# Second spectral layer on stacked 64-row halves, with part of the rectifiers on DVE

**Trace summary.** How to read it: one execution, slowest core, us unless ns; L and a number is a source line. 1 busy time by engine, 2 the same in 40 slices (tenths; PEclk the granted TensorE clock), 3 DMA queues, 4 the chain that set the end, 5 groups by cost and what they waited for, 6 DMA issues and landing times.

```text
span 68.2 us, 1887 instructions
## 1 busy us (share of the span) xinstructions
PE 61.9 (91%) x772; PEld 49.6 (73%) x772; DVE 42.9 (63%) x125; ACT 33.4 (49%) x76; POOL 30.6 (45%) x39
## 2 busy tenths in 40 slices
PE   4999994999999999999799999999999859999940
PEld 4955883977779966986586859867687658999710
DVE  0097991699006859801574969658999870995640
ACT  0742663040036946839924770229740889733400
POOL 2034559999800063992699994212544400000000
PEclk9999999999999999999999999999999999999999
DMA  0789950000000000000000000000000000000054
GB/s 0 224 190 354 412 235 2 10 0 10 0 0 0 5 10 0 0 0 0 0 0 0 0 10 0 0 0 5 0 0 0 0 0 10 0 0 0 0 167 141
DMA packets 2410, 3.04 MB, mean 45 GB/s; under 512 B 345, under 2 KB 2010, under 8 KB 2402
## 3 DMA queue, kind: packets, MB, share of 16 engines
q1 hardware_dynamic: 2112, 2.78, 11.8%
q10 hardware_dynamic: 290, 0.14, 1.1%
HBM read 2.40 MB, written 0.52 MB: 43 GB/s over the span
## 4 chain that ended last, share of the span: by engine, by line
PE 76%; DVE 11%; issue 4%; ACT 3%; POOL 1%; POOLq 1%; DVEq 0%
PE bank L810 53%; PE bank L821 14%; PE bank L987 6%; DVE rs L701 3%; PE bank L897 2%; DVE mx L693 2%; PE bank L962 2%; ACT absd L483 1%; POOLq L170 1%; POOL rstd L432 1%; DVE u L740 1%; ACT it L495 1%; DVE wt L680 1%; DVE dist L672 1%; DVE fin L769 1%
## 5 line engine op out<-in xcount | busy, mean ns | idle before, releaser
L701 DVE RECIPROCAL rs<-bank 128x256 f32<-128x256 f32 x4 | 7.0, 1758 | 3.3 <-PE bank L987 3.2
L693 DVE TENSOR_REDUCE mx<-bank 128x8 f32<-128x512 f32 x8 | 5.1, 685 | 4.2 <-PE bank L810 4.2
L810 PE MATMUL bank<-ones 128*128 128x128 f32 x18 | 5.0, 437 | 1.0 <-POOL ones L353 1.0
L512 ACT ACTIVATE pt<-bank 128x512 f32<-128x512 f32 x8 | 4.3, 591 | 3.1 <-PE bank L810 3.0
L821 PEld LDWEIGHTS bank<-ew,xn 128*32 128x32 f32 x256 | 3.6, 143 | 2.7 <-DVE xn L621 1.4
L821 PE MATMUL bank<-qp,diag 128*32 128x196 f32 (+5 forms) x128 | 5.5, 330 | 0.0
L393 POOL TENSOR_TENSOR qlo<-qh,qhr 128x512 fp32r<-128x512 f32 x2 | 2.5, 1272 | 5.7 <-ACT qh L489 5.7
L359 POOL TENSOR_TENSOR rstd<-vareps,mhalf 128x2 f32<-128x2 f32 x4 | 2.8, 691 | 5.1 <-DVE vareps L612 5.1
L821 PE MATMUL bank<-ew,xn 128*32 128x32 f32 x256 | 4.2, 230 | 0.9 <-issue 0.9
L821 PEld LDWEIGHTS bank<-qp,diag 128*32 128x32 f32 x128 | 4.1, 110 | 1.2
L810 PEld LDWEIGHTS bank<-ones 128*128 128x128 f32 x18 | 3.9, 310 | 1.2 <-POOL ones L353 1.0
(11 more groups left out here) (148 smaller groups left out, 166.0 us busy)
## 6 DMA issues: line engine op xcount, KB each, us to landing
cs<-in_const SPq DMA_DIRECT2D x1, 604.5 KB, 6.5
lw<-in_late SPq DMA_DIRECT2D x1, 560.0 KB, 5.5
xt<-in_x_tok SPq DMA_DIRECT2D x4, 128.0 KB, 3.5
xc<-in_x_chan SPq DMA_DIRECT2D x1, 512.0 KB, 6.9
out_tiles<-fin SPq DMA_DIRECT2D x4, 128.0 KB, 1.8
ew<-in_early ACTq DMA_DIRECT2D x1, 91.5 KB, 2.9
tw<-in_taps ACTq DMA_DIRECT2D x1, 48.0 KB, 4.5
rr<-in_rows ACTq DMA_DIRECT2D x1, 1.5 KB
```

Of the source, the lines that this page charges most:

```text
L512: act.activation(pt[:, b % 2, 2 * a:2 * a + 2, :], ps_t[a][:].rearrange("p (i n) -> p i n", i=2), ACT.Exp).then_inc(s_exp, 1)
L693: dve.tensor_reduce(mx[:, b % 2, q], ps_s[q][:].rearrange("p (i n) -> p i n", n=KEYS), AX_X, ALU.max).then_inc(s_mx, 1)
L701: dve.reciprocal(rs[:, b % 2], av_bank[b % 2][:, 256:512]).then_inc(s_rs, 1)
L810: return pe.matmul(o, lhsT, rhs, start=start, stop=stop, skip_group_check=True)
```

**Starting point.**

| what | value |
|---|---|
| median of 2 runs | 70.21 us (70.08 to 70.33) |
| the profiled execution | 70.01 us, span 68.2 us |
| PE busy | 61.9 us (91%) |
| PE weight loads | 49.6 us (73%) |
| DVE busy | 42.9 us (63%) |
| ACT busy | 33.4 us (49%) |
| chain that ended last | PE 76%, DVE 11%, issue 4%, ACT 3% |
| granted clock | 0.999 |

**Computes.**

```python
def _dht2d(x):
    y = jnp.einsum('bhwc,cd->bhwd', x, _cas(C))
    return jnp.einsum('vw,bhwd->bhvd', _cas(W), y)
...
xh = _dht2d(x).reshape(B, H, W, nb, bs)          # nb = 8 blocks of bs = 16
xn = jnp.roll(jnp.flip(xh, axis=(1, 2)), shift=(1, 1), axis=(1, 2))
w1a, w1b = (w1[0] + w1[1], w1[0] - w1[1])
o1k = relu(0.5 * (xh @ w1a + xn @ w1b) + b1[0])  # block-diagonal products
o1n = relu(0.5 * (xn @ w1a + xh @ w1b) + b1[1])
w2a, w2b = (w2[0] + w2[1], w2[0] - w2[1])
o2k = 0.5 * (o1k @ w2a + o1n @ w2b) + b2[0]
o2n = 0.5 * (o1n @ w2a + o2k @ w2b) + b2[1]
y = o2k + o2n
y = jnp.sign(y) * relu(jnp.abs(y) - 0.01)
out = _dht2d(y) / (W * C) + x
```

**Patch.** Both rectified halves are stored in one tensor o1 of 128 rows: for the low 64 output channels (h = 0), rows 0 to 63 hold the rectified k half and rows 64 to 127 the n half of the same channels; for the high 64 channels the two are swapped. Since the weights are block-diagonal in blocks of 16, a product over these 128 rows gives 64 output channels, and the two products write to different halves of the PSUM partitions. pm now has three parts (plus, minus, plus), so that the partner order is a shifted window of it. ACT makes the two quarters that stay on their rows, DVE the two that change rows, in place on its list right after pm. layer2 waits for both. The folded weights are made as six 64-wide products in place of three, and the copy of them is 384 columns wide, before 512.

```diff
@@ -85,7 +85,7 @@
 
 
 VECTORS = ["ln_g", "ln_b", "dw_b", "bq", "bv", "mq_b", "mk_b", "mv_b", "b2n", "mo_b", "b1k", "b1n",
-           "b2k", "pw0", "pw1"]
+           "b1s", "b2k", "pw0", "pw1"]
 VEC = {n: i for i, n in enumerate(VECTORS)}
 PH, CG = R * R, P // (R * R)
 SHIFTS = [(a, b) for a in (0, -1, 1, -2) for b in (0, -1, 1, -2)]
@@ -217,7 +217,7 @@
         ab = sb("ab", [C, 4, 16])
         abd = sb("abd", [C, 4, 8, 16])
         m1 = sb("m1", [C, C])
-        fl = sb("fl", [C, 4, C])
+        fl = sb("fl", [C, 3, C])
         ob = sb("ob", [C, 1])
         ksb = sb("ksb", [C, B, KEYS])
         mlp_row = sb("mlp_row", [P, C])
@@ -243,9 +243,8 @@
         x1 = sb("x1", [P, TILES, C])
         ct = sb("ct", [C, 2, 2, 2, 2 * SUMS])
         rd = sb("rd", [C, 2, 2, 2, SUMS])
-        pm = sb("pm", [C, 2, 2, 2, P])
-        o1k = sb("o1k", [C, 2, 2, 2, P])
-        o1n = sb("o1n", [C, 2, 2, 2, P])
+        pm = sb("pm", [C, 2, 2, 2, 3 * SUMS])
+        o1 = sb("o1", [P, 2, 2, 2, 2, P])
         yc = sb("yc", [C, 2, 2, 2, P])
         ys = sb("ys", [C, 2, 2, 2, P])
         yd = sb("yd", [P, 2, 2, 2, C])
@@ -284,7 +283,9 @@
 
         mo_g = lw[:, LATE["mo"][0]:LATE["mo"][0] + 2 * P]
         wqq, wvk, wvv, wmlp = (fw[:, i, :] for i in range(4))
-        w0, w1, wk, wn = (fl[:, i, :] for i in range(4))
+        w0, w1 = fl[:, 0, :], fl[:, 1, :]
+        wkn = fl[:, 2, :].rearrange("p (h n) -> p h n", h=2)
+        low_half, high_half = slice(0, 64), slice(64, P)
 
 
         d_x, d_early, d_taps, d_rows, d_const, d_late, d_xc, d_pick, d_out = (
@@ -313,9 +314,9 @@
         s_out, s_stats2, s_mv2, s_var2, s_rstd2, s_um, s_u, s_u2, s_ug, s_x1 = (
             sem("s_" + n) for n in ("out", "stats2", "mv2", "var2", "rstd2", "um", "u", "u2", "ug", "x1"))
 
-        s_ctps, s_ct, s_tps, s_rd, s_pm, s_o1, s_yps, s_yc, s_ys, s_ydps, s_yd, s_fps, s_fin = (
+        s_ctps, s_ct, s_tps, s_rd, s_pm, s_o1, s_o1d, s_yps, s_yc, s_ys, s_ydps, s_yd, s_fps, s_fin = (
             [sem(f"s_{n}{par}") for par in range(2)]
-            for n in ("ctps", "ct", "tps", "rd", "pm", "o1", "yps", "yc", "ys", "ydps", "yd", "fps", "fin"))
+            for n in ("ctps", "ct", "tps", "rd", "pm", "o1", "o1d", "yps", "yc", "ys", "ydps", "yd", "fps", "fin"))
 
         def tap_chunk(engine, c):
 
@@ -542,9 +543,11 @@
 
             def relus(g, par):
                 act.wait_ge(s_pm[par], 2 * g + 2)
-                src = pm[:, g, par]
-                act.activation(o1k[:, g, par], src, ACT.Relu, bias=vec("b1k")).then_inc(s_o1[par], 1)
-                act.activation(o1n[:, g, par], src, ACT.Relu, bias=vec("b1n")).then_inc(s_o1[par], 1)
+                n = PAIRS[par] + FIXED[par]
+                act.activation(o1[low_half, 0, g, par], pm[low_half, g, par, :, 0:P], ACT.Relu,
+                               bias=vec("b1k")[low_half]).then_inc(s_o1[par], 1)
+                act.activation(o1[high_half, 1, g, par], pm[high_half, g, par, :, n:n + P], ACT.Relu,
+                               bias=vec("b1n")[high_half]).then_inc(s_o1[par], 1)
 
             def back(g, par):
                 act.wait_ge(s_ydps[par], g + 1)
@@ -553,7 +556,7 @@
 
             def products():
                 act.wait_ge(s_flps, 1)
-                act.copy(fl[:], ps_mix[0][:].rearrange("p (a n) -> p a n", a=4)).then_inc(s_fl, 1)
+                act.copy(fl[:], ps_mix[0][:, 0:3 * P].rearrange("p (a n) -> p a n", a=3)).then_inc(s_fl, 1)
 
             def residual_high(g):
                 act.wait_ge(s_xc, g + 1)
@@ -746,14 +749,22 @@
                 dve.wait_ge(s_ug, b + 1)
                 dve.tensor_tensor(x1[:, t, :], ug[:, t, :], z(b), ALU.add).then_inc(s_x1, 1)
 
+            b1s = vec("b1s")
+
             def plus_minus(g, par):
 
-                na, nf = PAIRS[par], FIXED[par]
-                t, r = halves(g, par)[0], rd[:, g, par, :, 0:na + nf]
+                n = PAIRS[par] + FIXED[par]
+                t, r = halves(g, par)[0], rd[:, g, par, :, 0:n]
                 dve.wait_ge(s_rd[par], g + 1)
-                dve.tensor_tensor(pm[:, g, par, :, 0:na + nf], t, r, ALU.add).then_inc(s_pm[par], 1)
-                dve.tensor_tensor(pm[:, g, par, :, na + nf:P], t[:, :, 0:na], r[:, :, 0:na],
-                                  ALU.subtract).then_inc(s_pm[par], 1)
+                dve.tensor_tensor(pm[:, g, par, :, n:2 * n], t, r, ALU.subtract).then_inc(s_pm[par], 1)
+                dve.tensor_tensor(pm[:, g, par, :, 0:3 * n].rearrange("p b (a n) -> p b a n", a=3)[:, :, 0:3:2],
+                                  t.unsqueeze(2).broadcast_to([C, 2, 2, n]), r.unsqueeze(2).broadcast_to([C, 2, 2, n]),
+                                  ALU.add).then_inc(s_pm[par], 1)
+                dve.wait_ge(s_pm[par], 2 * g + 2)
+                dve.tensor_scalar(o1[high_half, 0, g, par], pm[low_half, g, par, :, n:n + P], b1s[low_half, 0:1], 0.0,
+                                  ALU.add, ALU.max).then_inc(s_o1d[par], 1)
+                dve.tensor_scalar(o1[low_half, 1, g, par], pm[high_half, g, par, :, 0:P], b1s[high_half, 0:1], 0.0,
+                                  ALU.add, ALU.max).then_inc(s_o1d[par], 1)
 
             def threshold(g, par):
                 y = mix_bank[g][par][:, 0:256].rearrange("p (b n) -> p b n", b=2)
@@ -1031,15 +1042,12 @@
                 mm(r, w1, ct[:, g, par, :, n:2 * n], start=False).then_inc(s_tps[par], 1)
 
             def layer2(g, par):
-                na, nf = PAIRS[par], FIXED[par]
-                o = mix_bank[g][par][:, 0:256].rearrange("p (b n) -> p b n", b=2)
                 pe.wait_ge(s_o1[par], 2 * g + 2)
-                mm(o, wk, o1k[:, g, par], start=True, stop=False)
-                src = o1n[:, g, par]
-                if nf:
-                    mm(o[:, :, na:na + nf], wn, src[:, :, na:na + nf], start=False)
-                mm(o[:, :, 0:na], wn, src[:, :, na + nf:P], start=False)
-                mm(o[:, :, na + nf:P], wn, src[:, :, 0:na], start=False).then_inc(s_yps[par], 1)
+                pe.wait_ge(s_o1d[par], 2 * g + 2)
+                for h, q in enumerate((low_half, high_half)):
+                    last = pe.matmul(mix_bank[g][par][q, 0:256], wkn[:, h], o1[:, h, g, par].rearrange("p b n -> p (b n)"),
+                                     start=True, stop=True, skip_group_check=True, tile_position=(0, 64 * h))
+                last.then_inc(s_yps[par], 1)
 
             def back_c(g, par):
                 pe.wait_ge(s_ys[par], g + 1)
@@ -1059,9 +1067,15 @@
                 for i in range(2):
                     mm(ps_mix[0][:, P * i:P * i + P], cas, bd1[:, i].rearrange("p a n -> p (a n)"), start=(i == 0))
                 at_, bt_ = (abd[:, i].rearrange("p a n -> p (a n)") for i in (2, 3))
-                mm(ps_mix[0][:, 2 * P:3 * P], at_, m1[:], start=False)
-                mm(ps_mix[0][:, 3 * P:4 * P], bt_, m1[:], start=False, stop=False)
-                mm(ps_mix[0][:, 3 * P:4 * P], at_, ident, start=False).then_inc(s_flps, 1)
+                for h, q in enumerate((low_half, high_half)):
+                    o = ps_mix[0][:, 2 * P + 64 * h:2 * P + 64 * h + 64]
+                    pe.matmul(o[low_half], at_[:, q], m1[:, q], start=False, stop=True, skip_group_check=True,
+                              tile_position=(0, 0))
+                    pe.matmul(o[high_half], bt_[:, q], m1[:, q], start=False, stop=False, skip_group_check=True,
+                              tile_position=(0, 64))
+                    last = pe.matmul(o[high_half], at_[:, q], ident[:, q], start=False, stop=True, skip_group_check=True,
+                                     tile_position=(0, 64))
+                last.then_inc(s_flps, 1)
 
             scores_q(0)
             values_in()
@@ -1130,6 +1144,7 @@
             "b1k": i["L1_conv_b1"][0], "b1n": i["L1_conv_b1"][1], "b2k": i["L1_conv_b2"][0],
             "b2n": i["L1_conv_b2"][1], "pw0": i["L0_conv_pw_w"][0], "pw1": i["L0_conv_pw_w"][1]}
     vecs = {n: np.asarray(v).reshape(C) for n, v in vecs.items()}
+    vecs["b1s"] = np.concatenate([vecs["b1n"][:64], vecs["b1k"][64:]])
 
     phases = lambda a: np.moveaxis(a.reshape(-1, 4, 2, 8, 2), (2, 4), (1, 2)).reshape(a.shape)
     spread = lambda v: np.tile(v.reshape(PH, CG).T, (PH, 1))
```

**Estimate beforehand.** It took the last 14 us as mostly PE-bound, with saved PE time turned into a wait for DVE. Delay at the last yc 1.2, less 0.2 recovered, plus 0.1 for weights: +1.1 on 70.2; predicted 71.2 us, range 70.2 to 72.0.

**Effect.** Change in run time: +6.4%.

The changed kernel is slower: 75.03 us in the median of 11 executions and 75.08 us in the profiled one, against 70.21 us before in the median of 2 and 70.01 in its profiled one. The ratio is 1.064, 95% interval 1.060 to 1.068, from executions of 74.53 to 75.08 us and, before, 70.06 to 70.33 us. The prediction was 71.2 us, range 70.2 to 72.0. The span of the profiled execution grew from 68.2 to 73.3 us.

The account below looks back on a forecast made before the run.

Parts of the forecast that it names:

- The direction and the mechanism: Last 14 us: DVE's added work delays x and the first threshold, turning saved PE time into waiting; +1.1 us on 70.2.
- 1.90 us of delay: First threshold of group zero on DVE: would start at 60.75 us instead of 58.85, after two longer DVE calls.
- a DVE call of 1.07 us: DVE's list before x and the first threshold: pm pair about 0.65 plus two rectifiers, 1.07 us a call, before 0.39.
- rectifiers 0.21 us apart: DVE's two new rectifiers per call: each like a 0.29 us hat operation, 0.21 us from start to start by estimate.
- ACT gains nothing: ACT in the second layer: still two rectifiers a call, of as many columns each, so no gain.
- The end of the tail: Last yc would start at 63.8 us, before 62.61; of these 1.2 us some 0.2 return in the last back_c.
- PE has idle time: PE at the end of the tail: its idle time lets some 0.2 of 1.2 us come back in the last back_c.
- The saved PE time: Second layer on PE: two overlapping 256-column products cut about 1.05 us a call to some 0.5, 2 us in all.
- The joined weights: Making the joined weights with six narrow products in place of three would add about 0.1 us.

**Why the prediction was wrong.**

The main cause is the longer list of DVE, which makes every later stage of the spectral block late; PE's falling clock adds to it. With DVE's new work alone added to the old kernel, the tail (from DVE's second pair of u operations to the end of its last operation) took 14.94 us in place of 12.13. With the narrow products alone it took 11.68. The changed kernel took 16.77, and 15.18 when PE was kept at work in its pauses with products that nobody reads. So of 4.64 us in the tail, 3.05 are DVE's and ACT's delay less what the narrow products save, and about 1.6 are the clock. The rest of the 5.1 us by which the span of the profiled execution grew lies outside the tail. It is 0.33 us ahead of it, of which 0.29 is there as early as the query products at 12.05 us (before 11.76), and 0.1 us behind the last operation. The cause of the 0.33 stays open; spans of the changed kernel at the same mean clock went from 72.7 to 73.3 us, so it is no more than their scatter.

Point by point:

- **The direction and the mechanism held.** I said that DVE's work, put ahead of x (the residual that PE's sums of the second group wait for) and of the first threshold, would turn the saved PE time into a wait for DVE. The trace shows it: PE waits 1.97 us for x, before 0.93, and the first threshold starts 8.35 us after the u pair, before 4.98; I had forecast 1.90 us of delay and it was 3.37.
- **The step that failed first: a DVE call of 1.07 us** (plus, minus and two rectifiers of one unit). It rested on rectifiers 0.21 us apart, estimated from the 0.29 us of an operation that stays on its rows; no row gave the distance of two starts. They were 0.38 us apart, and a call took 1.42 to 1.43 us, three of them on the path: 1.07 us more than I had summed. With rectifiers of the same size that stay on rows 0 to 63 the starts lay 0.27 us apart and the call took 1.17 to 1.21. About two thirds of the miss is the change of rows, the rest a size that was too small.
- **"ACT gains nothing" was too kind.** I took ACT's rectifiers as unchanged, as they have as many columns. They start 0.53 us apart, before 0.41, and from the copies ahead of them to the first one, and from the second one to the copy behind it, the starts draw apart by as much (0.84 and 0.53 us, before 0.71 and 0.40). Two of them stand ahead of the copy that pm(1,0), DVE's first call of the second group, waits for, so that call is another 0.4 us late: 3.54 us after x, before 3.14. With ACT's old rectifiers kept and DVE's new work added it came 3.15 us after x, so the new rectifiers are the cause. One is on rows 0 to 63 and the next on rows 64 to 127. That this change of rows holds them up, and not their 64 rows in place of 128, fits what DVE's do but no run shows it by itself.
- **The end of the tail came out 0.6 us too short, even at full clock.** I let the end be 1.0 us late where the second threshold result (ys) is 1.9 late, so that 0.9 come back. With idle products in PE's pauses the clock stayed at 1.00, and the tail behind the second ys shrank only from 5.24 to 4.93 us. In that trace the first-step back products of group one begin at 67.42 us, right behind the second-step ones of group zero, which stand ahead of them in PE's list and took up to there from 66.46 us. What became shorter there is the last second-layer call alone, 0.59 us and not 0.88.
- **The step that was missing: what a pause does to TensorE's clock.** I wrote that PE has idle time and took it for harmless. Behind the pauses of 1.97 and 1.46 us the granted clock was 0.50, that is 1.2 GHz, for 3.4 us each time. The first low stretch costs nothing here: with idle products in the later pauses alone the tail is 15.18 us, the same as with idle products in all of them. The second falls on the last layer and the back transforms, which are PE's own chain, and costs 1.6 us. The narrow products are part of this: the old kernel with DVE's new work has the first pause, but its wide layer fills the second, and the tail behind the second ys takes 5.08 us and not 6.50.
- **The saved PE time was put too high**, which the sum does not feel. I had 1.05 us a second-layer call and 2 us in all. Calls of four products took 1.10 us and those of three 0.88, the narrow form 0.58, so it is 1.64 us.
- **The joined weights**, made of six narrow products in place of three, were given 0.1 us. From the first key operation on DVE to the first turn of the maxima PE took 4.29 us, before 4.24: right, and small.

The terms of the forecast add up to 1.1 us, which makes 71.3 us; 71.2 was stated, and the slip is small against the miss. The sum of the profiled executions closes: 1.1 us forecast, 1.47 of DVE and ACT start distances, 0.6 in the tail, 1.6 of clock, 0.3 at the start and 0.1 at the end make 5.1 to 5.2 us.

**What to carry to other kernels.**

When work moves from a busy engine to another, price it in the receiver's ordered list, call by call, and take distances of starts from rows of the same kind, with the same change of rows; durations stay and overlap goes. Saved TensorE time is worth nothing while the next input comes later, and a pause that it opens can cost more than it saved, by the clock of what follows. An experiment that fills pauses with idle products tells the delay and the clock apart in one run.

**What the runs showed of the hardware that was not expected.**

- Start to start, two 64-row rectifiers on DVE took 0.38 us when input and output moved to other rows, and 0.27 us when they stayed, at durations of 0.35 and 0.34 us. By the Trainium skill, page VectorE: DVE Perf Modes, section Two Vector instructions with no wait between them, a DVE operation whose input or output starts in another group of 32 rows than the last one's did is held until all before it have ended; these runs agree. On ACT, two rectifiers on the lower and the upper 64 rows started 0.53 us apart and two on all 128 rows 0.41, with 0.51 both times. A run with two 64-row ones on the same rows is missing there.
- PE pauses of 1.96 to 1.97 us (three kernels, one of them without any narrow product), one of 1.72 us and one of 1.46 us were each followed by a granted clock of 0.50, when PE had begun to work again. One of 1.35 us with idle products behind the next layer call left it at 1.00; where 0.65 us of products and a second pause, of 1.50 us, came behind the same 1.35, it fell to 0.50 while PE still waited and stayed there for more than 6 us. The kernel with DVE's work alone also had an execution whose mean clock was 1.00. Its trace was not taken, but its list is the same, so a pause of about 2 us most likely does not bring a fall every time.
- Two products of 128x64 weights and 256 columns took 0.58 us together; the old form, 512 columns on the whole array, took 1.10 as four products and 0.88 as three.
